# Attention steps of a ViT tower: both mixes of the step before stand between the two score products

## The chip, the cores and the metric

One core of one Trainium2 chip runs the whole kernel. The metric is the device time of one execution in microseconds (us). The kernel before takes 1105.76 us (median of 3 runs, 1105.59 to 1106.03).

## What is computed

64 images are cut into 14 x 14 patches of 16 x 16 x 3 values and projected to 128 values (196 tokens an image). Then comes an attention block and a mixture-of-experts block, each behind a layer norm and added to its input. The reference calls the attention with the image as its sequence axis: at every one of the 196 places the 64 images attend to one another, causally, with 8 heads of 64. Cut to what matters here:

```python
out = einsum('bsk,ek->bse', patches, w) + b                 # tokens h
q, k, v = projections of layernorm(h)
scores = einsum('qbhd,kbhd->qkbh', q, k) * scale            # q, k: images; b: places
scores = where(causal, -1e6, scores)
prob = softmax(scores, axis=1)
h = h + einsum('qkbh,kbhd->qbhd', prob, v).reshape(...) @ Wo.T
# then h + mixture of experts of layernorm(h), weighted by a gate per image
```

All of it is float32, and the outputs are 64 x 196 x 128 values.

## The kernel before, in words

Stage one (to about 790 us) makes the tokens and the attention, stage two (from about 800 us) the mixture of experts. The change is in stage one alone.

A **tile** is 128 tokens: 2 places (index a) of 64 images. Stage one has 98 tiles, handled as 49 duos; tile e = 0 and e = 1 of duo n are worked on together. Each engine has its own instruction stream, written out by hand as a `step(n)` function and called for n = -3 to 50. Engines meet only at semaphores, and an engine that waits stands with everything that comes after it in its own order. The stages of a duo are spread over several steps, so that step n works on duo n+3 and n+2 (patch turning, projection to tokens), n+1 (normalized tokens turned, the product `keys`), n (scores, softmax, values), n-1 (mix) and n-2 (second norm turned).

TensorE (PE) in step n before the change, in this order (line numbers are those of the profile's kernel.py):

- `scores(n, 0)` (L803, matmuls L811): the scores of tile 0 for all heads, into the one PSUM bank `s_ps`. Weights are 64 columns of `zT`, the moving side is 512 columns of `kq`. It waits for `kq_done`.
- `mix(n-1, 0)` (L821, matmuls L831): probabilities times values of tile 0 of the duo before, 8 matmuls of 64 weight columns and 128 moving columns into `y_ps`. It waits for `pT_done` (ScalarE's copy of the turned probabilities), `vw_done`, `vw_moved` and `h1_done`, all of duos before n.
- `scores(n, 1)`: the same bank `s_ps`, so it first waits for `masked` (L808), that is, until VectorE has taken tile 0's scores out of the bank.
- `mix(n-1, 1)`.
- `values(n, 1, q)` and `values(n, 0, q)` (L792, L799 to L801), 12 matmuls of 512 columns with 128 weight columns.
- `turn_both(n)` (L760): waits for `masked` of both tiles, then for `z2_ready` (transposes L768) and for `z_ready` (transposes L773).
- `turn_x(n+2, 1, h)` (L745), `project(n+2, 0)` (L756), `turn_p(n, 0)` (L818), `project(n+2, 1)` (L756, waits for ScalarE's `xT_done`), `keys(n+1, i)` (L704 to L706), `turn_p(n, 1)`, `turn_x(n+3, 0, h)`.

Each float32 matmul of the source shows as two records, and the two places a of a score or mix product run side by side on two halves of the array's columns: 4 records for a `scores`, 16 for a `mix`.

VectorE (DVE) in step n: two `pack`s, `apply_mask(n, 0)` (L1035, reads `s_ps`, signals `masked`), `maximum(n, 0)` (L1040), `apply_mask(n, 1)`, `finish_norms` (L992 to L1003: three small operations, then the two `z` and the two `z2`), `sum_and_invert(n, 0)` (L1052, L1054), `maximum(n, 1)`, two `move_vw` (L1047), `zT_lo` (L1090), `add_attention` (L1063, waits for `pv_ready` of both mixes), statistics, `sum_and_invert(n, 1)`, more packs.

ScalarE (ACT) in step n: two `take_x` (L553), `exponent(n, 0)` (L590), six copies `take_vw` (L562), `take_z` (L577, L578), two `take_x`, `exponent(n, 1)`, `take_p(n, 0)` (L594), `take_z2`, four `take_kq` (L571), `take_p(n, 1)`, two small ones of the norm.

GpSimd (POOL) in step n: `shift(n, 0)` (L472, needs `max_done`), `divide(n, 0)` (L479, needs `inv_done`), `shift(n, 1)`, `divide(n, 1)`. SyncE's queue saves `h1` of duo n-1 once `h1_done` says so, and loads image strips.

The waits that the change touches:

```python
            def scores(n, e):
                pe.wait_ge(kq_done, n.count(4, 4))
                if e == 0:
                    until(pe, z2T_done, n.count(2, -4))
                else:
                    pe.wait_ge(masked, n.count(2, 1))
...
                if n.real():
                    pe.wait_ge(masked, n.count(2, 2))
                if last.real():
                    pe.wait_ge(z2_ready, last.count(2, 2))
```

Of the kernel before, what the change touches and what calls it, by code (L numbers as in the profile page):

```python
# [95 lines left out]
def until(eng, sem, value):  # L96

    if not isinstance(value, int) or value > 0:
        eng.wait_ge(sem, value)
# [44 lines left out]
def build(nc, x, tok_w, tok_b, wq, wkv, wo, router_w, w1, b1, w2, b2, part_w, out):  # L144
    h1_dram = nc.dram_tensor("h1_dram", (IMAGES, PLACES, D), F32, kind="Internal").ap()
    ctx = ExitStack()
    with ctx:
# [554 lines left out]
        def _(pe):  # L702
# [32 lines left out]
            def turn_x(m, e, h):  # L735

                pe.wait_ge(packed, m.count(4, 2 * e + h + 1))
                until(pe, xT_done, m.count(4, 2 * e + h - 1))
                if e == 0:
                    until(pe, kq_done, m.count(4, h - 7))  # L740
                elif m.plus(-2).real():
                    pe.wait_ge(vw_done, m.count(6, 2 * h - 10))
                for k in range(3):
                    row = (3 * h + k) * ROWS8
                    mm = pe.transpose(xT_ps[h][:, k * P:(k + 1) * P],  # L745
                                      patch[:, e, row:row + ROWS8, :].rearrange("p r c -> p (r c)"), ident[:, :])
                mm.then_inc(xT_ready, 1)

            def project(m, e):

                if e == 0:
                    until(pe, h0_done, m.count(2, 0))
                for h in range(HALVES):
                    pe.wait_ge(xT_done, m.count(4, 2 * e + h + 1))
                    for k in range(h * KT // 2, (h + 1) * KT // 2):
                        mm = pe.matmul(h_ps[:, e * D:(e + 1) * D], xT[:, e, k, :], twT[:, k, :],  # L756
                                       start=(k == 0), stop=(k == KT - 1))
                mm.then_inc(proj_ready, 1)

            def turn_both(n):  # L760

                key, last = n.plus(1), n.plus(-2)
# [4 lines that stand above are left out]
                    for e in range(2):  # L767
                        mm = pe.transpose(s_ps[:, (2 + e) * P:(3 + e) * P], z2[:, e, :], ident[:, :])  # L768
                    mm.then_inc(z2T_ready, 1)
                if key.real():  # L770
                    pe.wait_ge(z_ready, key.count(2, 2))
                    for e in range(2):
                        mm = pe.transpose(s_ps[:, e * P:(e + 1) * P], z[:, e, :], ident[:, :])  # L773
                    mm.then_inc(zT_ready, 1)

            def keys(m, i):

                if i == 0:
                    pe.wait_ge(zT_lo_done, m.count(1, 1))
                if m.plus(-1).real():  # L780
                    if i < 2:
                        pe.wait_ge(vw_done, m.count(6, 2 * i - 4))
                    else:
                        pe.wait_ge(vw_done, m.count(6, i - 3))
                        pe.wait_ge(vw_moved, m.count(2, i - 3))
                for q in range(2):
                    mm = mm3(kq_ps[i][:, q * 2 * P:(q + 1) * 2 * P], qk_hi[:, q, i, :], qk_lo[:, q, i, :],
                             zT_hi[:, :, :].rearrange("p a t -> p (a t)"), zT_lo[:, :, :].rearrange("p a t -> p (a t)"),
                             True, True)
                mm.then_inc(kq_ready, 1)  # L790

            def values(n, e, q):  # L792

                if e == 0:
                    pe.wait_ge(kq_done, n.count(4, q + 3))
                elif n.plus(2).real():
                    pe.wait_ge(xT_done, n.count(4, q + 9))
                o, vo = vw_ps[e][q], (vo_hi[:, q, :, :], vo_lo[:, q, :, :])
                pe.matmul(o[:, :], zT_hi[:, e, :], vo[0], start=True, stop=False)  # L799
                pe.matmul(o[:, :], zT_hi[:, e, :], vo[1], start=False, stop=False)  # L800
                pe.matmul(o[:, :], zT_lo[:, e, :], vo[0], start=False, stop=True).then_inc(vw_ready, 1)  # L801
# [7 lines that stand above are left out]
                for a in range(2):  # L809
                    t = slice(a * IMAGES, (a + 1) * IMAGES)  # L810
                    mm = pe.matmul(s_ps[t, :], zT[:, e, t], kq[:, :, e, t], start=True, stop=True)  # L811
                mm.then_inc(s_ready, 1)

            def turn_p(m, e):
                pe.wait_ge(p_ready, m.count(2, e + 1))
                until(pe, pT_done, m.count(2, e))
                for t in range(PAIRS):
                    mm = pe.transpose(t_ps[:, t * P:(t + 1) * P], pe_[:, e, 2 * t:2 * t + 2, :].rearrange("p h k -> p (h k)"), ident[:, :])  # L818
                mm.then_inc(pT_ready, 1)

            def mix(m, e):  # L821

                pe.wait_ge(pT_done, m.count(2, e + 1))
                if e == 0:
                    pe.wait_ge(vw_done, m.count(6, 6))
                    pe.wait_ge(vw_moved, m.count(2, 2))
                    until(pe, h1_done, m.count(2, 0))
                for t in range(PAIRS):
                    for a in range(2):
                        s = slice(a * IMAGES, (a + 1) * IMAGES)  # L830
                        mm = pe.matmul(y_ps[s, e * D:(e + 1) * D], pT[:, e, t, s], vw[:, e, a, t, :],  # L831
                                       start=(t == 0), stop=(t == PAIRS - 1))
                mm.then_inc(pv_ready, 1)

            def step(n):
                emb, key, prev, last = n.plus(2), n.plus(1), n.plus(-1), n.plus(-2)
                for e in range(2):
                    if n.real():
                        scores(n, e)
                    if prev.real():  # L840
                        mix(prev, e)
                if n.real():
                    for e in (1, 0):
                        for q in range(2):
                            values(n, e, q)
                turn_both(n)
                if emb.real():
                    turn_x(emb, 1, 0)
                    turn_x(emb, 1, 1)
                    project(emb, 0)  # L850
                if n.real():
                    turn_p(n, 0)
                if emb.real():
                    project(emb, 1)
                if key.real():
                    for i in range(PAIRS):
                        keys(key, i)
                if n.real():
                    turn_p(n, 1)
                if n.plus(3).real():  # L860
                    turn_x(n.plus(3), 0, 0)
                    turn_x(n.plus(3), 0, 1)
            steps(pe, step)


# [462 lines left out]
```

## Time and profile before

| | |
|---|---|
| median of 3 runs | 1105.76 us (1105.59 to 1106.03) |
| the profiled execution's own time | 1105.23 us |
| its span, first to last instruction | 1103.5 us |
| PE busy | 1059.7 us, 96% of the span |
| DVE busy, ACT busy, POOL busy | 792.7, 791.3, 229.3 us |
| mean granted TensorE clock | 0.99 of full |

A busy share is an average over two stages with different limits. The ends of matmuls are modelled in the records and overlap the next matmul, so a PE that shows 96% is not necessarily without gaps: a matmul's start tells more than its end. The profiled execution lies 1.7 us of time outside its span, and 0.5 us below the median.

### The profile page before, as it was taken

The page shows a single profiled execution, that of the slowest core. Times are in us where ns is not written, and L with a number is a line of the kernel's source. Part 1 is how long each engine was busy: PE and PEld are TensorE (multiplying, and loading weights), DVE is VectorE, ACT ScalarE, POOL GpSimd, SP SyncE. Part 2 cuts the span into 40 slices and gives each one's busy share as a digit, 9 for nine tenths or more (in the row PEclk, how much of TensorE's full clock was granted, in tenths as well). Part 3 has the DMA queues.
Part 4 walks back from the last instruction along what each step waited for, and adds up shares of the span by engine and source line. Part 5 has one row for each costly group of instructions (what it writes and reads, how often), then busy time and mean ns, then how long its engine had stood idle before and what let it go on. Part 6 is the DMA issues. An engine that isn't in the chain of part 4 may idle for free.

```text
span 1103.5 us, 23655 instructions
## 1 busy us (share of the span) xinstructions
PE 1059.7 (96%) x7739; PEld 921.3 (83%) x7739; DVE 792.7 (72%) x2325; ACT 791.3 (72%) x1673; POOL 229.3 (21%) x255
## 2 busy tenths in 40 slices
PE   3899999999999999999999999999499999999998
PEld 3788888888888888888888888887399999999997
DVE  1466677676677676676766777777678888888887
ACT  1567777777777777777677777777388888888885
POOL 2122222222232222222322232222200000000000
PEclk9999999999999999999999999999799999999999
DMA  9760706062416423460527060000001111111111
GB/s 180 151 106 11 111 21 101 6 110 51 71 25 94 76 43 53 69 101 16 82 40 111 11 106 11 11 11 11 25 16 44 45 45 44 44 44 44 44 44 47
DMA packets 114621, 62.74 MB, mean 57 GB/s; under 512 B 90939, under 2 KB 114264, under 8 KB 114520
## 3 DMA queue, kind: packets, MB, share of 16 engines
q1 hardware_dynamic: 114232, 60.98, 30.4%
q8 instruction: 57, 0.93, 0.4%
q10 hardware_dynamic: 288, 0.46, 0.2%
q14 instruction: 44, 0.36, 0.1%
HBM read 48.58 MB, written 12.85 MB: 56 GB/s over the span
## 4 chain that ended last, share of the span: by engine, by line
PE 94%; DVE 2%; SPq 1%; ACT 1%; DMA 1%; issue 0%; POOL 0%; DVEq 0%
PE bank L756 13%; PE bank L706 12%; PE bank L704 12%; PE bank L705 12%; PE bank L811 9%; PE bank L831 8%; PE bank L745 6%; PE bank L799 5%; PE bank L801 4%; PE bank L800 4%; PE bank L930 4%; PE bank L818 4%; PE bank L944 1%; SPq L293 1%; PE bank L768 1%; PE bank L773 1%
## 5 line engine op out<-in xcount | busy, mean ns | idle before, releaser
L562 ACT ACTIVATE vw<-bank 64x512 f32<-64x512 f32 x294 | 173.9, 592 | 30.9 <-PE bank L801 25.0
L655 ACT ACTIVATE g<-bank,b_col 128x392 f32<-128x392 f32 x256 | 150.4, 588 | 53.4 <-PE bank L706 44.2
L1035 DVE TENSOR_TENSOR sm<-bank,mask 128x512 f32<-128x512 f32 x98 | 67.7, 691 | 145.0 <-PE bank L811 145.0
L472 POOL TENSOR_TENSOR sm<-sm,smax 128x512 f32<-128x512 f32 x98 | 102.2, 1043 | 285.3 <-DVE smax L1040 285.3
L479 POOL TENSOR_TENSOR pe_<-pe_,sinv 128x512 f32<-128x512 f32 x98 | 102.5, 1046 | 282.5 <-DVE sinv L1054 282.5
L571 ACT ACTIVATE kq<-bank 128x512 f32<-128x512 f32 x196 | 117.2, 598 | 53.3 <-PE bank L706 35.4
L756 PE MATMUL bank<-twT,xT 128*128 128x128 f32 x1176 | 153.3, 281 | 0.0
L1225 DVE TENSOR_TENSOR g_lo<-g,g_hi 128x392 fp32r<-128x392 f32 x192 | 108.5, 565 | 54.0 <-ACT g_hi L663 51.2
L590 ACT ACTIVATE pe_<-sm 128x512 f32<-128x512 f32 x98 | 62.9, 642 | 117.2 <-POOL sm L472 117.1
L756 PEld LDWEIGHTS bank<-twT,xT 128*128 128x128 f32 x1176 | 140.3, 193 | 6.2
L831 PEld LDWEIGHTS bank<-vw,pT 128*64 128x64 f32 x1568 | 96.5, 139 | 52.3 <-issue 51.7
L704 PE MATMUL bank<-zT_hi,qk_hi 128*128 128x256 f32 x392 | 114.8, 293 | 1.7 <-DVE zT_lo L1090 1.7
L706 PE MATMUL bank<-zT_lo,qk_hi 128*128 128x256 f32 x392 | 110.7, 283 | 0.0
L705 PE MATMUL bank<-zT_hi,qk_lo 128*128 128x256 f32 x392 | 110.7, 282 | 0.0
L704 PE MATMUL bank<-zp_hi,w_hi 128*128 128x392 f32 x256 | 109.2, 426 | 0.0
L811 PE MATMUL bank<-kq,zT 128*64 128x512 f32 x392 | 105.7, 614 | 2.0 <-DVE sm L1035 0.9
L831 PE MATMUL bank<-vw,pT 128*64 128x128 f32 x1568 | 105.1, 276 | 0.0
L553 ACT ACTIVATE xT<-bank 128x384 f32<-128x384 f32 x196 | 85.2, 491 | 8.3 <-PE bank L745 7.9
L745 PE MATMUL bank<-ident,patch 128*128 128x128 f32 x588 | 82.2, 276 | 8.5 <-DVE patch L1015 8.1
L706 PE MATMUL bank<-zp_lo,w_hi 128*128 128x392 f32 x256 | 88.2, 344 | 0.0
L705 PE MATMUL bank<-zp_hi,w_lo 128*128 128x392 f32 x256 | 87.4, 341 | 0.0
L799 PE MATMUL bank<-vo_hi,zT_hi 128*128 128x512 f32 x196 | 82.2, 419 | 0.0
(141 smaller groups left out, 2310.0 us busy)
## 6 DMA issues: line engine op xcount, KB each, us to landing
xbuf<-in_x SPq DMA_DIRECT2D x84, 448.0 KB, 10.2
h_dram<-h SPq DMA_DIRECT2D x98, 64.0 KB, 2.1
h_in<-h_dram SPq DMA_DIRECT2D x64, 98.0 KB
out<-o_sb SPq DMA_DIRECT2D x64, 98.0 KB
w_raw<-in_L_ffn_W SPq DMA_DIRECT2D x2, 511.5 KB
w_raw<-in_L_ffn_W SPq DMA_DIRECT2D x2, 448.0 KB
tw_raw<-in_L_tok_w ACTq DMA_DIRECT2D x1, 384.0 KB, 3.2
wq_raw<-in_L_attn_Wq SPq DMA_DIRECT2D x1, 256.0 KB, 3.9
```

Source lines behind the costliest of these rows:

```text
L562: act.activation(vw[q * IMAGES:(q + 1) * IMAGES, e, a, :, :], vw_ps[e][q][a * IMAGES:(a + 1) * IMAGES, :].rearrange("p (t f) -> p t f", f= ...
L571: act.activation(kq[:, 2 * i:2 * i + 2, :, :], kq_ps[i][:, :].rearrange("p (h a t) -> p h a t", a=2, t=P), ACT.Copy).then_inc(kq_done, 1)
L655: act.activation(g[:, ring(j, s, halves, 4), :], bank[ring(j, s, halves, 3)][:, 0:PT], ACT.Gelu, bias=b1_col[:, t:t + 1]).then_inc(gelu_do ...
L704: pe.matmul(o, a_hi, b_hi, start=start, stop=False)
L705: pe.matmul(o, a_lo, b_hi, start=False, stop=False)
L706: return pe.matmul(o, a_hi, b_lo, start=False, stop=stop)
L745: mm = pe.transpose(xT_ps[h][:, k * P:(k + 1) * P], patch[:, e, row:row + ROWS8, :].rearrange("p r c -> p (r c)"), ident[:, :])
L756: mm = pe.matmul(h_ps[:, e * D:(e + 1) * D], xT[:, e, k, :], twT[:, k, :], start=(k == 0), stop=(k == KT - 1))
L799: pe.matmul(o[:, :], zT_hi[:, e, :], vo[0], start=True, stop=False)
L811: mm = pe.matmul(s_ps[t, :], zT[:, e, t], kq[:, :, e, t], start=True, stop=True)
L831: mm = pe.matmul(y_ps[s, e * D:(e + 1) * D], pT[:, e, t, s], vw[:, e, a, t, :], start=(t == 0), stop=(t == PAIRS - 1))
L1225: dve.tensor_tensor(g_lo[:, b, :], g[:, b, :], g_hi[:, b, :].bitcast(F32), ALU.subtract).then_inc(g_ready, 1)
```

## The change

The two mixes of duo n-1 now both stand between `scores(n, 0)` and `scores(n, 1)`. Nothing else is changed: the same instructions with the same waits on their semaphores, in another order on TensorE's stream.

```diff
             def step(n):
                 emb, key, prev, last = n.plus(2), n.plus(1), n.plus(-1), n.plus(-2)
-                for e in range(2):
-                    if n.real():
-                        scores(n, e)
-                    if prev.real():
-                        mix(prev, e)
                 if n.real():
+                    scores(n, 0)
+                if prev.real():
+                    mix(prev, 0)
+                    mix(prev, 1)
+                if n.real():
+                    scores(n, 1)
                     for e in (1, 0):
                         for q in range(2):
                             values(n, e, q)
```

## Rows read from the trace of the kernel before

**Rows 1.** Busy time per stretch, in us (x instructions): step 1 to 45, then stage two

```profile
core 0: us, PE busy (x) PEld busy (x) DVE busy (x) ACT busy (x) POOL busy (x), PEclk, DMA share, GB/s
59.10:740.10 681.00, 680.48 (x5579) 575.40 (x5578) 486.77 (x1537) 493.83 (x1080) 186.14 (x180) 1.00 0.36 59
800.00:1103.50 303.50, 299.28 (x1605) 280.43 (x1604) 244.60 (x608) 243.26 (x480) 14.26 (x32) 0.99 0.14 42
```

**Rows 2.** Waits by the engine that stood still: us in total, times, longest

```profile
DVE sm L1035 <- PE bank L811: 145.0, 98, 2.7
PE bank L818 <- POOL pe_ L479: 3.8, 1, 3.8
PE bank L811 <- DVE sm L1035: 0.9, 1, 0.9
```

**Rows 3.** Timeline of one step's front: start, length, engine, work [idle before]

```profile
406.70 0.59 ACT L594 ACTIVATE pT<-bank 128x512 f32<-128x512 f32 x1
407.19 1.08 PE L811 MATMUL bank<-kq,zT 128*64 128x512 f32 x4
407.67 0.14 PEld L831 LDWEIGHTS bank<-vw,pT 128*64 128x64 f32 x2 [0.29 <-issue]
408.10 1.04 PE L831 MATMUL bank<-vw,pT 128*64 128x128 f32 x16
408.31 0.69 DVE L1035 TENSOR_TENSOR sm<-bank,mask 128x512 f32<-128x512 f32 x1 [2.62 <-PE bank L811]
409.12 0.23 PEld L811 LDWEIGHTS bank<-kq,zT 128*64 128x64 f32 x4 [0.22 <-issue]
409.15 1.08 PE L811 MATMUL bank<-kq,zT 128*64 128x512 f32 x4
409.60 0.17 PEld L831 LDWEIGHTS bank<-vw,pT 128*64 128x64 f32 x2 [0.26 <-issue]
410.03 1.07 PE L831 MATMUL bank<-vw,pT 128*64 128x128 f32 x16
410.27 0.69 DVE L1035 TENSOR_TENSOR sm<-bank,mask 128x512 f32<-128x512 f32 x1 [0.54 <-PE bank L811]
410.88 0.63 ACT L590 ACTIVATE pe_<-sm 128x512 f32<-128x512 f32 x1 [2.41 <-POOL sm L472]
411.03 0.50 PE L799 MATMUL bank<-vo_hi,zT_hi 128*128 128x512 f32 x1
```

**Rows 4.** Timeline, first scores of steps 1, 26 and 48

```profile
59.10 1.08 PE L811 MATMUL bank<-kq,zT 128*64 128x512 f32 x4
...
422.32 1.08 PE L811 MATMUL bank<-kq,zT 128*64 128x512 f32 x4
...
768.45 1.08 PE L811 MATMUL bank<-kq,zT 128*64 128x512 f32 x4 [0.25 <-ACT kq L571]
```

**Rows 5.** Durations of one record at L831 and L811: ns min/median/max

```profile
L831 PE MATMUL bank<-vw,pT x1568: 272/273/476, 60.0 to 783.6; 128*64 128x128 f32 x196
L811 PEld LDWEIGHTS bank<-kq,zT x392: 132/134/137, 44.6 to 770.5; 128*64 128x64 f32 x196
```

**Rows 6.** Chain that ended last, in that step: start, us, what

```profile
408.27 0.87 PE bank L831 x16
...
410.23 0.88 PE bank L831 x16
```

**Rows 7.** Timeline of VectorE and of TensorE's loads later in that step

```profile
411.46 1.11 DVE L1003 TENSOR_SCALAR z<-h,moments,rstd 128x128 f32<-128x128 f32 x4
413.66 0.37 PEld L768 LDWEIGHTS bank<-ident,z 128*128 128x128 f32 x2
413.99 1.42 DVE L1047 COPY vw<-bank 64x512 f32<-64x512 f32 x2
416.21 0.47 PEld L818 LDWEIGHTS bank<-ident,pe_ 128*128 128x128 f32 x4
416.42 0.43 DVE L1090 TENSOR_TENSOR zT_lo<-zT,zT_hi 128x256 fp32r<-128x256 f32 x1 [1.02 <-ACT zT L578]
```

**Rows 8.** Timeline of GpSimd and ScalarE in the same step

```profile
413.48 1.04 POOL L479 TENSOR_TENSOR pe_<-pe_,sinv 128x512 f32<-128x512 f32 x1 [2.64 <-DVE sinv L1054]
412.03 3.67 ACT L562 ACTIVATE vw<-bank 64x512 f32<-64x512 f32 x6 [0.52 <-PE bank L801]
417.01 0.65 ACT L590 ACTIVATE pe_<-sm 128x512 f32<-128x512 f32 x1
```

**Rows 9.** Timeline of the last step that has scores (step 48)

```profile
774.23 1.04 POOL L479 TENSOR_TENSOR pe_<-pe_,sinv 128x512 f32<-128x512 f32 x1 [2.12 <-DVE sinv L1054]
776.99 0.63 ACT L590 ACTIVATE pe_<-sm 128x512 f32<-128x512 f32 x1
```

## The prediction, made before the changed kernel was built

> **What bounds the kernel now.** I read the busy time by stretch first: in steps 1 to 45 TensorE is busy 680.48 of 681.00 us, VectorE 487 and ScalarE 494 [rows 1]. TensorE's order of work sets the pace there; stage two (the second stretch) has none of the changed code and is left alone. The list of waits then seems to say that the wait under change costs nothing: scores waited 0.9 us in all for the mask [rows 2]. But ends of matmuls are modelled and cover the gap behind them, so I read starts in one step's timeline [rows 3]. All steps repeat it; from the first scores of step 1 (59.10) to those of step 48 (768.45) are 47 periods, 15.09 us on average [rows 4].
>
> Call the start of `scores(n, 0)` T = 407.19. From there: mix 0 starts at 408.10 (0.91 later), scores 1 at 409.15 (1.05 later), mix 1 at 410.03 (0.88), the first value matmul at 411.03 (1.00). Together 3.84 us [rows 3].
>
> Now what each piece needs. The last of mix 0's 16 records starts where the group ends less one record: 408.10 + 1.04 - 0.27 = 408.87 [rows 3, 5]. They come in 8 pairs, so seven gaps take 0.77 and one pair 0.11, and a mix wants 0.88 us; the chain of waits has the two mixes at 0.87 and 0.88 [rows 6], so I take 1.75 for both. Scores 1 could have started at 408.87 + 0.11 = 408.98. It started at 409.15, and the reason stands beside it: the mask of tile 0 ends at 408.31 + 0.69 = 409.00, and the weight load of scores 1 begins 0.12 later, at 409.12 [rows 3]. So the step pays some 0.17 us for this wait, hidden under modelled ends.
>
> **The change, part by part.**
>
> *Removed: the wait for the mask.* With two mixes ahead, TensorE comes to scores 1 at T + 0.91 + 1.75 = 409.85; the mask is out at 409.00 and released at 409.12. Its cover is 0.73 us.
>
> *The seams.* Before: into scores 0, scores to mix, mix to scores, scores to mix, mix to values. After: into scores 0, scores to mix, mix to mix, mix to scores, scores to values. A seam from scores to mix costs nothing visible: the mix's load goes out at 409.60, when the scores' second pass starts, and the mix follows at 410.03, so a pass is 0.43 us [rows 3]. Mix to mix I take as the inside of a mix, 0.11 a pair. Mix to scores without a wait is not in the trace. Bounds: nothing, as at scores to mix, where shape and weight width are alike; or one load of 0.134 us in the open [rows 5]. Scores 0, which starts from an empty array, has a first pass of 407.67 - 407.19 = 0.48, and scores 1 has 409.60 - 409.15 = 0.45, against 0.43 running. I take nothing, the nearest row being the load at 409.60 under running scores, and keep 0.13 for the range. The seam into the 128-column values: mix 1's last record starts at 410.03 + 1.07 - 0.27 = 410.83, streams 0.11, and the value load comes 0.09 after that [rows 3, 5]. I put the same 0.09 behind the last pass of scores 1.
>
> The Trainium skill bears on the mix-to-scores seam: its page "TensorE: Matmul & The Clock Gate" (The mechanism, under Part 3) says that a weight load overlaps running matmuls only when it goes to another row group. All these loads use all 128 rows, so by that rule each would be exposed; the loads of a mix at 409.60 under the running scores speak against it. By the rule the gain is 0.13 us a step smaller.
>
> *Sum for a step.* After: 0.91 (scores 0) + 1.75 (two mixes) + 0.86 (two passes of scores 1) + 0.09 (seam) = 3.61 us against 3.84. Gain 0.23 us: 0.17 of wait and the rest of starting scores 1 from an emptied array.
>
> *Moved: scores 1 is later, and so is VectorE.* This decides whether the 0.23 is kept. Scores 1 starts at 409.85 rather than 409.15; its mask follows after 1.12 now, after 1.10 with a running first pass, so mask 1 starts at 410.95 instead of 410.27: 0.68 us later. VectorE then works without idle time to the end of `move_vw`, so all of that is 0.68 later. Who waits for it:
> - `turn_both`. The last of the four norm results ends at 411.46 + 1.11 = 412.57; after the change 413.25, released to a load at 413.37 (0.12 as above). TensorE's load stands at 413.66, after the change at 413.43 [rows 7]. Margin 0.06 us. This is what is late next; I count it as just hidden.
> - `zT_lo`. VectorE is free at 415.41, then 416.09; it would start `zT_lo` at 416.42 - 0.23 = 416.19 [rows 7]. Margin 0.10, and the 1.02 us of idle time ahead of it takes up the whole delay.
> - `turn_p(n, 0)`. GpSimd's division ends at 414.52, then 415.20; TensorE wants it at 416.21 - 0.23 = 415.98 [rows 7, 8]. Hidden.
> - GpSimd's second shift follows that division, 415.20 to 416.24; ScalarE takes it at 417.01 - 0.23 = 416.78 [rows 8]. Hidden by 0.54.
>
> *Moved: mix 1 earlier.* Its probabilities are copied by 406.70 + 0.59 = 407.29 [rows 3] and it now wants them at about 408.97. Its result is ready earlier, for an add on VectorE that comes over 6 us later: no gain. The mixes issue no DMA, and nothing on SyncE's or GpSimd's queue changes its place.
>
> *ScalarE.* Its six `vw` copies wait for the values (0.52 idle) and come 0.23 earlier with them, at 411.80; the exponent ahead ends at 411.51, unchanged against T [rows 3, 8]. All that follows to the next step moves along.
>
> *The ends of the stage.* Step 0 has no mix. Steps 1 to 47 gain 0.23 each. In step 48 TensorE stands 3.8 us in `turn_p` for the second division [rows 2], and the path to the end goes by the second exponent: the division starts at 774.23 + 0.68 = 774.91 and ends at 775.95, the shift ends at 776.99, and the exponent starts at about 777.02, where it now starts at 776.99 [rows 9]. So this step gives nothing, and costs nothing.
>
> **The sum.** 47 x 0.23 = 10.8 us. The profiled execution: span 1103.5 to 1092.7, own time 1105.23 to 1094.4. The median of the runs is 0.5 above that execution, so 1105.76 - 10.8 = 1095.0 us.
>
> **The rivals.**
>
> 1. *The load of scores 1 is exposed* (0.05 to 0.13 us). For it: scores 0 and scores 1 both have a longer first pass than running ones. Against: mix loads go out under scores. The gain is 0.10 to 0.18 a step, 4.7 to 8.5 us: 1097.3 to 1101.1, middle 1099. Chance 0.15. Here the skill's rule above, if it held, would put the time at an estimated 1101.
>
> 2. *The removed wait comes back in `turn_both`*: the margin is 0.06. If the release behind a busy queue takes 0.25 instead of 0.12, TensorE stands 0.07 a step there, 3.3 us back: 1098.3. For it: a chain of eight VectorE operations without slack; against: ScalarE's `xT` copy stands as a later meeting point that absorbs a few hundredths. Chance 0.10.
>
> 3. *Nothing is gained*: the list of waits is right, the start of scores 1 is set by TensorE's own emptying, and the seams cost the same in any order. 1105.8 within 0.2. For it: behind mix 1, which waits for nothing, the next load comes 0.20 after the last record's start, and behind mix 0 0.25, hardly more. Against: the first is a load of 128 columns after one of 64, the second is not, and it lies just 0.12 behind the end of the mask. Chance 0.07.
>
> 4. *Slower*: the seams cost the same (no gain), while scores 1 is a whole mix with its seam, 1.00 us, later. Then the last norm result ends at 413.57, is released at 413.69, and TensorE, which still comes at 413.66, waits 0.03 and pays another 0.03 from load to first matmul as at scores 1: 0.06 x 47 = 2.8, plus 0.3 in step 48, where division and shift would push the exponent to 777.3. That is 1108.9. The point from which it decides is a delay of VectorE of 0.97. Chance 0.04.
>
> The forecast itself has 0.64.
>
> **How the numbers follow.** The likeliest case is 1095.0; the sizes in it are read to a hundredth, so its gain is 0.21 to 0.26 a step, 1093.5 to 1095.9. To leave out no more than 2 in 10 the range goes to rivals 2 and 1 but not to the whole of 1: 1093.5 to 1099.5. A change of 0.2% (2.2 us) is about what a measurement of this kernel can tell from none. Faster by more: forecast, 1 and 2, 0.89. Same: rival 3, 0.07. Slower: rival 4, 0.04.
>
> **What the changed profile would show.** First scores of steps 1 and 48 some 698.5 apart instead of 709.35. In a step: mix records x32 without a break over 1.75 us; scores 1 starting 2.66 after scores 0, with a first pass of 0.43 (0.48 or more means rival 1); values 3.61 after scores 0; the load of L768 not later than 413.43 - 407.19 = 6.24 after T, and no gap ahead of it (a gap means rival 2); the idle time ahead of `zT_lo` down from 1.02 to about 0.1; idle time ahead of mask 1 up from 0.54 to about 1.2. The prediction is wrong if values start 3.8 after scores 0, or if the period falls less than the front of the step does.

## The result and the profile after

The changed kernel takes 1093.55 us (median of 4 runs, 1093.36 to 1094.87) beside 1105.81 for the kernel before (4 runs): a ratio of 0.9892, 95% interval 0.9875 to 0.9909. Forecast were 1095.0, with a range of 1093.5 to 1099.5. The profiled execution took 1094.87 with a span of 1093.1 us (1105.23 and 1103.5 before).

First the busy time by stretch, which answers to [rows 1]; the columns are the same, the first stretch is again steps 1 to 45:

```profile
core 0: us, PE busy (x) PEld busy (x) DVE busy (x) ACT busy (x) POOL busy (x), PEclk, DMA share, GB/s
59.54:730.05 670.51, 670.50 (x5579) 569.26 (x5578) 487.01 (x1537) 494.53 (x1080) 186.06 (x180) 1.00 0.37 59
```

The same 5579 matmul records fit into 670.5 us instead of 681.0, at the same full granted clock. VectorE and ScalarE are as busy as before. TensorE looks as full as it did: the share of busy time shows neither the stall of before nor its absence now.

The first scores of step 1 and step 48 in the timeline, to set beside [rows 4]:

```profile
59.54 0.65 PE L811 MATMUL bank<-kq,zT 128*64 128x512 f32 x2
...
757.92 0.65 PE L811 MATMUL bank<-kq,zT 128*64 128x512 f32 x2 [0.25 <-ACT kq L571]
```

They are 698.38 us apart, 10.97 less than before: 0.233 us for each of 47 steps. Now the front of one step in the timeline, to set beside [rows 3]:

```profile
417.15 1.08 PE L811 MATMUL bank<-kq,zT 128*64 128x512 f32 x4
417.63 0.14 PEld L831 LDWEIGHTS bank<-vw,pT 128*64 128x64 f32 x2 [0.29 <-issue]
418.06 1.92 PE L831 MATMUL bank<-vw,pT 128*64 128x128 f32 x32
418.28 0.69 DVE L1036 TENSOR_TENSOR sm<-bank,mask 128x512 f32<-128x512 f32 x1 [2.61 <-PE bank L811]
419.70 0.25 PEld L811 LDWEIGHTS bank<-kq,zT 128*64 128x64 f32 x4
419.81 1.03 PE L811 MATMUL bank<-kq,zT 128*64 128x512 f32 x4
420.77 0.19 PEld L799 LDWEIGHTS bank<-vo_hi,zT_hi 128*128 128x128 f32 x1 [0.81 <-issue]
420.77 0.50 PE L799 MATMUL bank<-vo_hi,zT_hi 128*128 128x512 f32 x1
420.85 0.64 ACT L590 ACTIVATE pe_<-sm 128x512 f32<-128x512 f32 x1 [2.41 <-POOL sm L472]
420.88 0.69 DVE L1036 TENSOR_TENSOR sm<-bank,mask 128x512 f32<-128x512 f32 x1 [1.19 <-PE bank L811]
```

With T = 417.15 the reader sees 32 mix records in one group, scores 1 at T + 2.66 (forecast 2.66), values at T + 3.62 (3.61), and 1.19 us of idle time ahead of the second mask (about 1.2). The load of scores 1 goes out at 419.70, when the last mix records start (418.06 + 1.92 - 0.27 = 419.71), and its matmul follows 0.11 later: nothing of the load is exposed. The second pass of scores 1 starts 0.43 behind the first, the running length, as forecast. This differs from the rule that the prediction weighed (the Trainium skill, "TensorE: Matmul & The Clock Gate", The mechanism), by which a load overlaps running matmuls only in another row group; both use all rows here, and the measurement decides. The same section also lets a load into a background weight buffer go ahead; with that sentence the trace agrees, but no run here shows which buffer a load goes to.

Later in the step, VectorE and TensorE's loads, beside [rows 7]:

```profile
422.08 1.11 DVE L1004 TENSOR_SCALAR z<-h,moments,rstd 128x128 f32<-128x128 f32 x4
423.41 0.37 PEld L768 LDWEIGHTS bank<-ident,z 128*128 128x128 f32 x2
424.61 1.42 DVE L1048 COPY vw<-bank 64x512 f32<-64x512 f32 x2
425.96 0.47 PEld L818 LDWEIGHTS bank<-ident,pe_ 128*128 128x128 f32 x4
426.15 0.42 DVE L1091 TENSOR_TENSOR zT_lo<-zT,zT_hi 128x256 fp32r<-128x256 f32 x1
```

The last norm result ends at T + 6.04 (forecast 6.06) and the load of `turn_both` stands at T + 6.26 (6.24, the earliest at which TensorE wants it). VectorE is free 0.12 us before `zT_lo` (forecast 0.10; 1.02 idle before).

In step 48 the second exponent, T + 8.54 before [rows 4, 9], starts at 766.43 - 757.92 = T + 8.51. It was forecast to give nothing; the row names the shift as its releaser:

```profile
764.36 1.04 POOL L479 TENSOR_TENSOR pe_<-pe_,sinv 128x512 f32<-128x512 f32 x1 [2.77 <-DVE sinv L1055]
766.43 0.63 ACT L590 ACTIVATE pe_<-sm 128x512 f32<-128x512 f32 x1 [0.22 <-POOL sm L472]
```

### The profile page after: what moved, and what is told of

Read it like the earlier page. It is cut to its first block, busy times and chain, and to the rows that moved or that the text cites. A ratio compares the mean times of both kernels' runs of the same rounds, so it can differ in the third digit from the quotient of the medians.

```text
span 1093.1 us, 23655 instructions
## 1 busy us (share of the span) xinstructions
PE 1048.8 (96%) x7739; PEld 914.2 (84%) x7739; DVE 793.2 (73%) x2325; ACT 792.5 (72%) x1673; POOL 229.2 (21%) x255
## 4 chain that ended last, share of the span: by engine, by line
PE 94%; DVE 2%; SPq 1%; DMA 1%; ACT 1%; issue 0%; POOL 0%; DVEq 0%
PE bank L756 13%; PE bank L704 12%; PE bank L706 12%; PE bank L705 12%; PE bank L811 8%; PE bank L831 8%; PE bank L745 6%; PE bank L799 5%; PE bank L801 4%; PE bank L931 4%; PE bank L800 4%; PE bank L818 4%; PE bank L945 1%; SPq L293 1%; DMA xbuf<-in_x 1%; PE bank L768 1%
## 5 line engine op out<-in xcount | busy, mean ns | idle before, releaser
L831 PEld LDWEIGHTS bank<-vw,pT 128*64 128x64 f32 x1568 | 90.1, 138 | 27.6 <-issue 27.0
L811 PE MATMUL bank<-kq,zT 128*64 128x512 f32 x392 | 103.3, 605 | 1.4 <-DVE sm L1036 0.9
L831 PE MATMUL bank<-vw,pT 128*64 128x128 f32 x1568 | 95.4, 275 | 0.0
```

## The experiments

All in one table first. "Steps" is the time from the first scores of step 1 to those of step 48 in the profile, which start-up and stage two don't touch; "period" is the usual length of a step. Times of the kernel before beside the later runs were 1106.38, 1106.30 and 1105.96 us in three groups; each ratio is to the times taken beside it.

| kernel | median us | ratio to before (95%) | steps us | period us |
|---|---|---|---|---|
| before (first profile) | 1105.76 | | 709.35 | 15.133 |
| before_again | 1106.21 | 1.0002 (0.9993 to 1.0011) | 709.58 | 15.134 |
| the change | 1093.55 | 0.9892 (0.9875 to 0.9909) | 698.38 | 14.900 |
| after_again | 1094.44 | 0.9890 (0.9873 to 0.9906) | 698.46 | 14.900 |
| quarter | 1096.10 | 0.9905 (0.9889 to 0.9922) | 701.10 | 14.921 |
| no_mix_between | 1148.27 | 1.0379 (1.0358 to 1.0400) | 750.62 | 16.007 |
| norm_twice | 1094.72 | 0.9894 (0.9878 to 0.9911) | 698.82 | 14.906 |
| norm_3x | 1101.55 | 0.9963 (0.9950 to 0.9977) | 703.04 | 14.994 |
| norm_4x | 1112.39 | 1.0065 (1.0051 to 1.0079) | 715.01 | 15.248 |
| norms_first | 1094.51 | 0.9890 (0.9875 to 0.9905) | 698.38 | 14.900 |
| x_before_z | 1087.35 | 0.9828 (0.9815 to 0.9841) | 691.31 | 14.747 |
| both_moves | 1087.14 | 0.9824 (0.9811 to 0.9838) | 691.31 | 14.747 |
| before_both_moves | 1097.86 | 0.9925 (0.9911 to 0.9938) | 702.24 | 14.980 |
| x_before_z_3x | 1100.28 | 0.9953 (0.9939 to 0.9966) | 702.81 | 14.993 |

One entry of the steps is not like the others: in quarter's profile the granted TensorE clock was at its lower level, 1.2 GHz, from 755.1 to 758.6 us, inside step 47. That step took 14.81 us, where it took 13.31 with the change; some 1.5 of quarter's 701.10 us is this, and the period is the number to compare. In every other profile the clock stayed at 2.4 GHz from step 1 to step 47.

**How sure is the size: both kernels once more**

No edit in either.

> The changed kernel once more, with 5 rounds beside the kernel before. Theory: 47 steps gain 0.233 us each (period 15.133 to 14.900 us), and nothing else differs, so the difference of the medians is 11.0 us, 1094.8 if before is at 1105.8. Rival: the change gives another 1 to 1.5 us outside the 47 steps (start of the stage, its last step, or stage two); then the difference stays above 12 us, and the stretches before step 1 or after step 48 are shorter than before.

> The kernel before, once more, against itself. Theory: the 47 steps from step 1 to step 48 take 709.35 us in every profile, and what differs between runs of one kernel lies in front of step 1 (where the first loads land) and in stage two; ratio 1.000, with the start of step 1 anywhere from 57.9 to 59.8 us. Rival: the start of step 1 is always near 59.1 for this kernel; then the changed kernel's extra 1 us of gain beyond its steps needs a cause of its own.

The steps repeat to 0.1 and 0.2 us. The medians differ by 11.9 us, the steps by 10.9 to 11.2. The missing microsecond is not found in the profiles: step 1 starts at 59.54 and 59.29 with the change, at 59.10 and 59.19 without, and the time from step 48 to the end is 335.22 and 335.51 with it, 335.06 and 335.16 without. The stretches outside the steps are, if anything, longer with the change. The profiled executions could not show it, though: with the change they are the slowest of their groups (1094.87 and 1094.97), without it they lie some 0.5 below their medians (1105.23 and 1105.72), so that they differ by only 10.4 and 10.8 us. Runs of the kernel before spread from 1104.77 to 1107.26. Part of that goes with the granted clock: 7 of its 42 runs in the later groups had a mean of 0.990 or more and took 1105.1 us on average, the other 35 took 1106.2. The expected scatter of the start of step 1 (57.9 to 59.8) was not seen for this kernel itself, whose two profiles have 59.10 and 59.19; the rival there, that the extra 1 us needs a cause of its own, is not excluded. So the steps' 11.0 us are settled, and the cause of the further 1 us stays open.

**Is it the mask's wait, or the number of seams? (quarter)**

The edit, cut to its core against the changed kernel; `mix` takes the pairs to do as an argument, and the comments are added here:

```diff
                     mix(prev, 0)
-                    mix(prev, 1)
+                    mix(prev, 1, range(1))          # its first 4 records
                 if n.real():
                     scores(n, 1)
+                if prev.real():
+                    mix(prev, 1, range(1, PAIRS))   # the other 12
```

> Mix 0 and only the first quarter of mix 1 (4 of its 16 records, 0.22 us) stand between the two scores, the rest of mix 1 behind scores 1. Theory (the gain is the mask's wait, some 0.18 us, and 0.05 of starting scores 1 from an emptied array): 0.22 us of cover is just enough, scores 1 starts at T + 2.00 (the mask releases at T + 1.93), values at T + 3.61 to 3.65, period 14.90 to 14.94, total 1094 to 1096; VectorE's second mask starts only 0.05 later than before (T + 3.1). Rival (the order of the seams makes the gain: one scores-to-mix and one mix-to-values seam less): this kernel has both seams back, period about 15.1, total 1105.

The timeline of one step, T = 431.81 (a mix is L832 here, the mask L1041):

```profile
431.81 1.08 PE L811 MATMUL bank<-kq,zT 128*64 128x512 f32 x4
432.73 1.26 PE L832 MATMUL bank<-vw,pT 128*64 128x128 f32 x20
432.94 0.69 DVE L1041 TENSOR_TENSOR sm<-bank,mask 128x512 f32<-128x512 f32 x1 [2.61 <-PE bank L811]
433.75 0.23 PEld L811 LDWEIGHTS bank<-kq,zT 128*64 128x64 f32 x4
433.82 1.04 PE L811 MATMUL bank<-kq,zT 128*64 128x512 f32 x4
434.68 0.84 PE L832 MATMUL bank<-vw,pT 128*64 128x128 f32 x12
435.44 0.50 PE L799 MATMUL bank<-vo_hi,zT_hi 128*128 128x512 f32 x1
```

The mask ends at 433.63, the load goes out 0.12 later, and the matmul 0.07 after it, one mix spacing (0.11) behind the last of the 20 records' pairs, so without any delay: scores 1 at T + 2.00 to 2.01 (2.00 expected), values at T + 3.63, period 14.921; the median of 1096.10 us is 0.1 above the range expected. Both seams are back and 0.21 of the 0.23 us is kept. The seams are not the gain; 0.22 us more of other work between the scores is. The rest of the second mix adds 0.02 us a step.

**What does the uncovered wait cost? (no_mix_between)**

```diff
                 if n.real():
                     scores(n, 0)
+                    scores(n, 1)
                 if prev.real():
                     mix(prev, 0)
                     mix(prev, 1)
-                if n.real():
-                    scores(n, 1)
```

> Both mixes stand behind scores 1, nothing covers the mask. Theory: TensorE stands until the mask is released at T + 1.93, scores 1 at T + 1.96, then 0.88 + 1.75 + 0.13: values at T + 4.72 instead of 3.85, period 16.00, 47 x 0.87 = 41 us more than before: 1147. Rival (the wait is hidden by something else of TensorE, such as emptying, and the seams count): one seam less than before, 1105 or a little less.

```profile
459.06 1.08 PE L811 MATMUL bank<-kq,zT 128*64 128x512 f32 x4
460.18 0.69 DVE L1036 TENSOR_TENSOR sm<-bank,mask 128x512 f32<-128x512 f32 x1 [2.61 <-PE bank L811]
461.02 1.08 PE L811 MATMUL bank<-kq,zT 128*64 128x512 f32 x4 [0.89 <-DVE sm L1036]
461.90 1.95 PE L831 MATMUL bank<-vw,pT 128*64 128x128 f32 x32
463.77 0.50 PE L799 MATMUL bank<-vo_hi,zT_hi 128*128 128x512 f32 x1
```

Scores 1 at T + 1.96, values at T + 4.71 (forecast 4.72), 1148.3 us (1147). Scores 1 starts at the same T + 1.96 as in the kernel before: there, too, the mask set it, though the list of waits showed 0.9 us in all [rows 2]. Here the stall outgrows the modelled ends of the matmuls, and the row names it.

**How far may VectorE be late at turn_both? (norm_twice, norm_3x, norm_4x)**

```diff
                 if key.real():
                     until(dve, zT_ready, key.count(1, 0))
+                    dve.tensor_scalar(spare[:, :], h0[:, key.tile(0) % HALF_W, :], moments[:, 0, 0, 0:1],
+                                      rstd[:, 0, 0:1], ALU.subtract, ALU.mult)
```

Once, twice and three times, into a spare tile; 0.26 us each.

> The changed kernel with one more operation of VectorE (128x128, about 0.26 us from start to start, into a spare tile) ahead of the four norm results. In the changed kernel the load of turn_both comes 0.02 us late and this is absorbed at project(n+2, 1), where TensorE waits for ScalarE and loses 0.17 us in any case. Theory: TensorE reaches turn_both 0.28 us late, 0.17 of it is absorbed there, 0.11 a step remains: period 15.01, total 5 us above the changed kernel. Rival A (VectorE has no weight on the path at all): no change. Rival B (nothing is absorbed): period 15.16 to 15.18, 12 to 13 us above the changed kernel, that is slower than before the change.

> The changed kernel with two more VectorE operations (0.52 us) ahead of the norm results. One more cost nothing: its weight load of L768 came 0.15 later, at T + 6.41, but the second load of L768 (which goes out with the first transpose) stayed at 6.49. Theory: the last norm result comes at T + 6.56, the load at 6.67, the transpose 0.03 later, 0.21 to 0.31 late; 0.17 of that is absorbed at project(n+2, 1): 0.04 to 0.14 a step remains, 2 to 7 us above the changed kernel. Rival (turn_both still hides it behind the values): no change. Rival (nothing absorbed): 10 to 14 us above.

> Three more operations (0.77 us). Theory: 0.26 us more than with two, all of it on the path now: 14 to 19 us above the changed kernel, 1109 to 1113. Rival: VectorE's delay goes elsewhere first (the second exponent or zT_lo), then more than 0.26 a step is added.

The first expectation failed: one more operation costs 0.3 us in all, where 5 were expected. That is what its rival A (VectorE has no weight on the path at all) would give; the next two kernels exclude that rival. Its timeline (T = 432.30; L768 is L769 in it):

```profile
437.48 1.11 DVE L1005 TENSOR_SCALAR z<-h,moments,rstd 128x128 f32<-128x128 f32 x4
438.71 0.21 PEld L769 LDWEIGHTS bank<-ident,z 128*128 128x128 f32 x2 [0.19 <-issue]
438.78 0.38 PE L769 MATMUL bank<-ident,z 128*128 128x128 f32 x2
```

The load went out at T + 6.41 instead of 6.26, but the transpose started at T + 6.48 to 6.49, as in the changed kernel (where the second load of L768 marks it). Behind a 512-column matmul the load stands 0.23 us ahead of its transpose, so it may be late by some 0.15 and cost nothing. The change was not late at `turn_both` at all, against what that expectation says: norms_first, below, has the load at the same T + 6.26 with results that were ready a microsecond earlier.

With two more operations (T = 435.72) it is late:

```profile
441.16 1.11 DVE L1005 TENSOR_SCALAR z<-h,moments,rstd 128x128 f32<-128x128 f32 x4
442.38 0.20 PEld L769 LDWEIGHTS bank<-ident,z 128*128 128x128 f32 x2 [0.45 <-issue]
442.42 0.41 PE L769 MATMUL bank<-ident,z 128*128 128x128 f32 x2
```

The first transpose is at T + 6.70, 0.21 late; the second starts 0.14 behind it instead of 0.11, so that all that follows is 0.24 late. The period is 0.094 longer (0.04 to 0.14 expected): some 0.15 was absorbed. A third operation adds 0.254 a step, its whole length. So the norm results may come about 0.27 us later than in the changed kernel (6.04 + 0.51 - 0.24 = 6.31) before TensorE stands, and about 0.42 later before the kernel is any slower. norm_4x, with VectorE 0.65 + 0.77 us later than in the kernel before, is slower than that kernel: the rival that ended slower names the right place, `turn_both`, but it takes a delay of some 1.3 us in all (0.65 of the change, 0.27 and 0.15 as above, and the gain of 0.23), where the rival, without a gain, put 0.97. (norm_3x is 7 us above the changed kernel where its steps give 4.7; its step 1 starts at 60.92, 1.4 later, the extra operations being in the steps of the start-up too.)

**Where was it absorbed, and what is the next stall? (x_before_z, norms_first, both_moves, before_both_moves, x_before_z_3x)**

The changed kernel still has a stall where TensorE waits for ScalarE's `xT`:

```profile
425.96 0.47 PEld L818 LDWEIGHTS bank<-ident,pe_ 128*128 128x128 f32 x4
426.01 0.88 ACT L553 ACTIVATE xT<-bank 128x384 f32<-128x384 f32 x2
426.07 0.60 PE L818 MATMUL bank<-ident,pe_ 128*128 128x128 f32 x4
426.56 0.74 PEld L756 LDWEIGHTS bank<-twT,xT 128*128 128x128 f32 x6
426.56 0.82 PE L756 MATMUL bank<-twT,xT 128*128 128x128 f32 x5
```

Inside a run of matmuls of one shape where TensorE doesn't wait, a load goes out one matmul ahead. At 426.56 load and matmul start together, right after the first `xT` copy. This can be the sign of a load that had to wait. It is no proof: load and matmul also start together at 420.77 above, at the seam from 64 to 128 columns, where nothing was waited for. The run settles it.

Both edits, cut; `...` and the headings are added here:

```diff
# x_before_z: ScalarE
+                if emb.real():
+                    take_x(emb, 1, 0)
                 if key.real():
                     take_z(key)
                 if emb.real():
-                    take_x(emb, 1, 0)
                     take_x(emb, 1, 1)
# norms_first: VectorE
+                finish_norms(n)
                 if n.real():
                     ...
                     apply_mask(n, 1)
-                finish_norms(n)
```

> The changed kernel, and ScalarE copies xT (n+2, tile 1, first half) ahead of the two copies of z instead of behind them. Theory: TensorE's remaining stall is at project(n+2, 1), where matmul and load start together 0.066 us late and the pair after them 0.10 late: 0.17 in all. The copy now ends 0.55 us earlier, the stall goes, but 0.02 us of turn_both's lateness is no longer absorbed: gain 0.15 a step, 46 steps, 7 us below the changed kernel: about 1087. Rival: z comes 0.37 us later, VectorE's zT_lo with it, and keys or the second division become late: same or slower than the changed kernel.

> The changed kernel, and VectorE finishes the norms ahead of the second mask, in the idle time of 1.2 us there. Theory: the norm results are ready at about T + 4.2 instead of 6.04, so turn_both is not late; but the 0.02 us was absorbed anyway: period 14.90, same time as the changed kernel within 0.2%. Rival: the second mask, now about 0.35 later (T + 4.1), delays softmax and turn_both (which waits for the masks): slower; or the whole VectorE chain frees TensorE somewhere else: faster by more than 2 us.

> Both moves on top of the change (ScalarE's xT copy first, VectorE's norms first). Theory: the stall of 0.17 us at project(n+2, 1) goes entirely, since turn_both is not late any more: period 14.73, about 7.8 us below the changed kernel, 1086. Rival: as for the moves alone, a late zT_lo or second division takes it back.

> The same two moves on the kernel before the change. Theory: the mask's wait in front of scores 1 (0.23 a step) is another one than the stall at project (0.17 a step), so the two gains add: period 15.133 - 0.17 = 14.96, about 1098. Rival (the two stalls share one cause, ScalarE's chain that starts at the values): no gain here, 1106.

> The two extra operations on the kernel in which ScalarE copies xT ahead of z, so that TensorE no longer stalls at project(n+2, 1). Theory: nothing absorbs the lateness there, 0.21 to 0.31 a step, 10 to 14 us above that kernel (1087.3): 1097 to 1101.5, that is no better than norm_3x. Rival: the lateness is absorbed elsewhere (another cushion), 2 to 7 us above, 1089 to 1094.

ScalarE's move gives 0.153 us a step on top of the change, 1087.35 us. Its timeline (a project is L757):

```profile
435.69 0.49 ACT L553 ACTIVATE xT<-bank 128x384 f32<-128x384 f32 x1
436.19 0.47 PEld L819 LDWEIGHTS bank<-ident,pe_ 128*128 128x128 f32 x4
436.63 0.97 PEld L757 LDWEIGHTS bank<-twT,xT 128*128 128x128 f32 x8
436.74 0.94 PE L757 MATMUL bank<-twT,xT 128*128 128x128 f32 x7
```

The load is 0.11 ahead of its matmul again. VectorE's move alone gives nothing, as expected (period 14.900), though the moved work ran later than that expectation had it: the norm results came at T + 5.03 (4.2 expected), the second mask started at T + 4.95 (4.1). One small operation, L996, took 1.03 us there instead of 0.16, in every one of steps 8 to 43, and ended with GpSimd's shift, which had started just before it (L993 and L999, outside the shift, kept 0.15 and 0.16):

```profile
420.02 1.04 POOL L472 TENSOR_TENSOR sm<-sm,smax 128x512 f32<-128x512 f32 x1 [5.19 <-DVE smax L1041]
420.05 1.03 DVE L996 SCALAR_TENSOR_TENSOR newt<-newt,guess 128x4 f32<-128x4 f32 x1
```

A second mask 1.2 us later than in the changed kernel cost nothing. VectorE's move gives nothing beside the other either (both_moves has the same 14.747 as x_before_z, where 14.73 was expected: the 0.02 us that `turn_both` was to give back does not exist). On the kernel before, both moves give 0.153 a step as well (14.980; 14.96 expected): the mask's stall and this one have separate causes and their gains add. And x_before_z_3x is 0.246 a step above x_before_z, where norm_3x was 0.094 above the changed kernel; both end at the same 14.99. This shows where 0.15 us were absorbed: a TensorE that comes late to the `xT` wait loses less there. The rows of norm_3x say the same: against the changed kernel TensorE is 0.24 late at `turn_p(n, 0)` and 0.09 late after `project(n+2, 1)`. x_before_z is the kernel to keep, both_moves is within 0.2% of it.

## Why the prediction was right, point by point

- *The stall of 0.17 us under modelled ends.* Right. The load at mask end plus 0.12 stood in the kernel before, in quarter and in no_mix_between, whatever TensorE had to do between.
- *The seams.* Right to 0.01 us: mix to mix 0.11 a pair, mix to scores nothing, scores to values 0.09 behind the last pass. Rival 1 (an exposed load) is excluded by the load at 419.70.
- *Gain per step.* 0.23 forecast, 0.233 measured; 47 steps 10.8 forecast, 10.97 measured. The median moved by 12.3 at first and 11.9 with more runs; 1 us of this is not accounted for. The forecast of 1095.0 stands 0.6 above the 1094.4 of the second measurement and 1.5 above the first, which lies only 0.05 inside the low end of the range. The mechanism carries the 11 us; that the first median still fell into the range with the further 1 us on top is luck.
- *VectorE 0.68 us later, just hidden.* The delay was 0.65: the last norm result came at T + 6.04 instead of T + 5.39. The margin at `turn_both` was given as 0.06; the runs put it at about 0.27. The term that was mis-sized is the moment at which the result is wanted: I took the load's place, but what must not move is the transpose 0.23 us behind it. Rival 2 was therefore further away than its chance of 0.10 says.
- *The cushion at project.* It was named only as something that absorbs a few hundredths. It was 0.15 us a step, a stall larger than half of the change's gain.
- *Step 48 gives nothing.* Right: T + 8.51 for the exponent instead of 8.54, and the time from the first scores of step 48 to the end is some 0.1 to 0.5 us longer, not shorter.
- *Rival 3 (no gain)* falls with quarter and no_mix_between.
- *Rival 4 (slower)* is the right mechanism at too early a point: norm_4x, slower by 6 us, shows it.

## What to carry to other kernels

A queue that looks 96% busy can still stand: read the starts. A weight load that begins together with its matmul, or a gap of more than one pass between starts, can mark a wait that the busy time and the list of waits cover with modelled ends; it can also be a seam between shapes, so test it by moving work. To hide a wait for another engine it is enough to put as much more work between as the wait lasts (0.22 us more did nearly what 0.88 more did); what is moved beyond that only delays the engine behind it, so count that engine's chain to the next point where the two meet, and measure the margin to the matmul, not to its load.

## What the runs showed of the hardware that was not expected

Behind 512-column matmuls the weight load of a following transpose stands 0.23 us ahead of it, and can be 0.15 us late without moving it (norm_twice), while between 128-column matmuls it stands 0.11 ahead. The stall at `xT` cost 0.15 us a step though the first matmul started only 0.05 later than TensorE could have (426.07 + 0.60 - 0.27 + 0.11 = 426.51 against 426.56). The record starts show the rest: behind the first matmul of `project(n+2, 1)` the second starts 0.21 later, in x_before_z 0.11 later, so that 0.05 at the first became 0.15 from the second on. A VectorE operation on 4 values a partition took 1.03 us instead of 0.16 where it fell beside GpSimd's shift (norms_first; both_moves and before_both_moves have the same 1.04); why, no run here shows. Between the kernel before and the changed one, VectorE's, GpSimd's and ScalarE's operations kept their median durations to 0.01 us while the step around them became shorter.
